# Norms of keys and values handled once for two steps, with a ring of six steps and sums five behind

### What does this kernel compute?

```python
def _gn(v, G=32, eps=1e-5):
    g = v.reshape(B_, G, C_ // G, H_, W_)
    m = jnp.mean(g, axis=(2, 3, 4), keepdims=True)
    s = jnp.var(g, axis=(2, 3, 4), keepdims=True)
    return ((g - m) / jnp.sqrt(s + eps)).reshape(v.shape)

def _layernorm(x, w, b):
    mean = jnp.mean(x, axis=-1, keepdims=True)
    std = jnp.std(x, axis=-1, keepdims=True, ddof=1)
    return (x - mean) / (std + EPS) * w + b

# x: (8, 256, 128, 128); n = 128 * 128 tokens, 16 heads of 16 channels
def _L0_conv_ref(x, w_qkv, b_qkv, kln_w, kln_b, vln_w, vln_b):
    qkv = jnp.einsum('bchw,oc->bhwo', x, w_qkv) + b_qkv
    qkv = qkv.reshape(b, n, HEADS, -1)
    q, k, v = jnp.split(qkv, 3, axis=-1)
    k = _layernorm(k, kln_w, kln_b)
    v = _layernorm(v, vln_w, vln_b)
    kv = jnp.einsum('bnhd,bnhe->bhde', k, v) / n
    out = jnp.einsum('bnhd,bhde->bnhe', q, kv)
    return out.reshape(b, h, w, c).transpose(0, 3, 1, 2)

x = x + _L0_conv_ref(_gn(x), ...)
```

### Which lines change?

The constants `KVS`, `LAG` and `SIGS` go from 5, 4, 3 to 6, 5, 4. The root on ScalarE, eps and product on GpSimd, and the reciprocal on VectorE are each done once for two steps, over twice the elements; the last two steps keep their own way. GpSimd scales the values of step w - 3 in its turn w instead of w - 2. Four small matrices of the end (`m_hi`, `m_lo`, `s_mat`, `t_mat`) have no memory of their own any more but lie in a part of the ring.

```diff
@@ -38,9 +38,9 @@
 ALL = slice(0, GT)
 LAST_TILES = [slice(t, t + 1) for t in range(GT)]
 
-KVS = 5
-LAG = 4
-SIGS = 3
+KVS = 6
+LAG = 5
+SIGS = 4
 YS = 4
 OUTS = 8
 MIX_BANKS = 6
@@ -137,10 +137,6 @@
         g_mat = sb("g_mat", [P, 2, C + 1], fp32)
         l_mat = sb("l_mat", [P, 2, PACK], fp32)
         l_sc = sb("l_sc", [P, 2, PACK], fp32)
-        s_mat = sb("s_mat", [P, 2, P], fp32)
-        t_mat = sb("t_mat", [P, 2, P], fp32)
-        m_hi = sb("m_hi", [P, 2, HALVES, P], fp16)
-        m_lo = sb("m_lo", [P, 2, HALVES, P], fp16)
         stats = sb("stats", [P, HALVES, UNITS, 6], fp32)
         chan = sb("chan", [P, HALVES, 2], fp32)
         dev = sb("dev", [P, HALVES], fp32)
@@ -172,6 +168,10 @@
         first_x = passing[:, 2 * (KVS - 1), :]
 
         o_sb = passing
+        m_hi = passing[:, OUTS, 0:2 * P].bitcast(fp16).rearrange("p (g a c) -> p g a c", g=2, a=HALVES)
+        m_lo = passing[:, OUTS, 2 * P:4 * P].bitcast(fp16).rearrange("p (g a c) -> p g a c", g=2, a=HALVES)
+        s_mat = passing[:, OUTS + 1, 0:2 * P].rearrange("p (g c) -> p g c", g=2)
+        t_mat = passing[:, OUTS + 1, 2 * P:4 * P].rearrange("p (g c) -> p g c", g=2)
 
         at = [0]
 
@@ -428,18 +428,20 @@
                 pool.wait_ge(hi_ready, q + 1)
                 nc.gpsimd.tensor_tensor(y_lo(u, a), ys[:, q % YS, :], y_hi(u, a), ALU.subtract).then_inc(split_ready, 1)
 
-            def sigmas(s):
-                pool.wait_ge(sigma_ready, s + 1)
-                i = s % KVS
-                nc.gpsimd.tensor_tensor(kv[:, i, :, :, J], sigma[:, s % SIGS, :, :],
-                                        eps_h[:, None, :].to_broadcast([P, GT, 2 * HEADS]),
+            def sigmas(b):
+                pool.wait_ge(sigma_ready, b + 1)
+                i, j = 2 * b % KVS, 2 * b % SIGS
+                k_and_v = kv[:, i:i + 2, :, :, J].rearrange("p s t h -> p (s t) h")
+                nc.gpsimd.tensor_tensor(k_and_v, sigma[:, j:j + 2, :, :].rearrange("p s t h -> p (s t) h"),
+                                        eps_h[:, None, :].to_broadcast([P, 2 * GT, 2 * HEADS]),
                                         ALU.add).then_inc(pool_sig, 1)
-                pool.wait_ge(pool_sig, s + 1)
-                nc.gpsimd.tensor_tensor(sig_kv[:, s % SIGS, :, :], kv[:, i, :, 0:HEADS, J],
-                                        kv[:, i, :, HEADS:, J], ALU.mult).then_inc(sig_kv_ready, 1)
+                pool.wait_ge(pool_sig, b + 1)
+                nc.gpsimd.tensor_tensor(sig_kv[:, j:j + 2, :, :].rearrange("p s t h -> p (s t) h"),
+                                        k_and_v[:, :, 0:HEADS], k_and_v[:, :, HEADS:], ALU.mult)\
+                    .then_inc(sig_kv_ready, 1)
 
             def scale_v(s):
-                pool.wait_ge(inv_ready, s + 1)
+                pool.wait_ge(inv_ready, s // 2 + 1)
                 i = s % KVS
                 v = kv[:, i, :, HEADS:, :]
                 nc.gpsimd.tensor_tensor(v, v, sig_kv[:, s % SIGS, :, :, None].to_broadcast([P, GT, HEADS, D]),
@@ -450,13 +452,13 @@
 
             for q in range(len(WINDOW_JOBS), len(WINDOW_JOBS) + PRELUDE):
                 low(q)
-            for w in range(STEPS + 1):
-                for q in jobs_at(w - 1) if w else []:
+            for w in range(STEPS + 2):
+                for q in jobs_at(w - 1) if 0 < w <= STEPS else []:
                     low(q)
-                if w >= 2:
-                    scale_v(w - 2)
-                if 1 <= w < STEPS - 1:
-                    sigmas(w - 1)
+                if w >= 3:
+                    scale_v(w - 3)
+                if w >= 2 and w % 2 == 0 and w < STEPS:
+                    sigmas(w // 2 - 1)
 
         @block.scalar
         def _(act):
@@ -530,6 +532,11 @@
                 nc.scalar.activation(squares_at(s).rearrange("p (t h j) -> p t h j", t=GT, j=J)[:, tiles, :, :],
                                      kv[:, s % KVS, tiles, :, 0:J], ACT.Square).then_inc(squared, 1)
 
+            def roots_of_two(b):
+                act.wait_ge(summed, 2 * b + 2)
+                t = sigma[:, 2 * b % SIGS:2 * b % SIGS + 2, :, :]
+                nc.scalar.activation(t, t, ACT.Sqrt, scale=1.0 / (D - 1)).then_inc(sigma_ready, 1)
+
             def roots(s, tiles=ALL):
                 act.wait_ge(summed, s + 1 + tiles.start)
                 t = sigma[:, s % SIGS, tiles, :]
@@ -581,8 +588,8 @@
                 if w in SCALE_ROWS_AT:
                     scale_rows(*divmod(SCALE_ROWS_AT.index(w), 2))
                 squares(w)
-                if w >= 1:
-                    roots(w - 1)
+                if w >= 2 and w % 2 == 0:
+                    roots_of_two(w // 2 - 1)
                 for q in jobs_at(w):
                     high(q)
             for tiles in LAST_TILES:
@@ -709,9 +716,10 @@
                                   squares_at(s).rearrange("p (t h j) -> p t h j", t=GT, j=J)[:, tiles, :, :],
                                   AX.X, ALU.add).then_inc(summed, 1)
 
-            def invert(s):
-                dve.wait_ge(sig_kv_ready, s + 1)
-                dve.reciprocal(sig_kv[:, s % SIGS, :, :], sig_kv[:, s % SIGS, :, :]).then_inc(inv_ready, 1)
+            def invert(b):
+                dve.wait_ge(sig_kv_ready, b + 1)
+                both = sig_kv[:, 2 * b % SIGS:2 * b % SIGS + 2, :, :]
+                dve.reciprocal(both, both).then_inc(inv_ready, 1)
 
             wide = [P, 2, P // PACK, PACK]
             heads = mask.rearrange("p (k c) -> p k c", c=PACK)[:, None, :, :].to_broadcast(wide)
@@ -790,7 +798,7 @@
             def last_scales(s):
 
                 k_and_v, scale = kv[:, s % KVS, :, :, :], sig_kv[:, s % SIGS, :, :]
-                dve.wait_ge(sigma_ready, s + 1 + (GT - 1 if s == STEPS - 1 else 0))
+                dve.wait_ge(sigma_ready, STEPS // 2 + (GT if s == STEPS - 1 else 0))
                 own(dve.tensor_tensor(k_and_v[:, :, :, J], sigma[:, s % SIGS, :, :],
                                       eps_h[:, None, :].to_broadcast([P, GT, 2 * HEADS]), ALU.add))
                 own(dve.tensor_tensor(scale, k_and_v[:, :, 0:HEADS, J], k_and_v[:, :, HEADS:, J], ALU.mult))
@@ -799,7 +807,7 @@
             def scale_last(tiles):
                 s = STEPS - 1
                 v = kv[:, s % KVS, tiles, HEADS:, :]
-                dve.wait_ge(inv_ready, s + 1)
+                dve.wait_ge(inv_ready, STEPS // 2 + 1)
                 dve.tensor_tensor(v, v, sig_kv[:, s % SIGS, tiles, :, None].to_broadcast(
                     [P, tiles.stop - tiles.start, HEADS, D]), ALU.mult).then_inc(last_scaled, 1)
 
@@ -807,15 +815,15 @@
                 add_bias(w)
                 if w >= 1:
                     sum_squares(w - 1)
-                if w >= 2:
-                    invert(w - 2)
+                if w >= 3 and w % 2 == 1:
+                    invert((w - 3) // 2)
                 if w in CHORE_AT:
                     chore(CHORE_AT.index(w))
 
             for tiles in LAST_TILES:
                 add_bias(STEPS - 1, tiles)
             sum_squares(STEPS - 2)
-            invert(STEPS - 3)
+            invert(STEPS // 2 - 2)
             for tiles in LAST_TILES:
                 sum_squares(STEPS - 1, tiles)
             last_scales(STEPS - 2)
@@ -1008,7 +1016,7 @@
                     pe.matmul(small[:, 4:8], mask, gl_max[:, :], start=True, stop=True).then_inc(setup_scale, 1)
                 if s >= LAG:
                     accumulate(s - LAG)
-            for s, waiting in zip(range(STEPS - LAG, STEPS), (9, 6, 0, 0)):
+            for s, waiting in zip(range(STEPS - LAG, STEPS), (0, 9, 6, 0, 0)):
                 accumulate(s)
                 unread(waiting)
             multiply_t()
```

### Where does the old version spend its time?

How to read it: one execution, slowest core, us unless ns; L and a number is a source line. 1 busy time by engine, 2 the same in 40 slices (tenths; PEclk the granted TensorE clock), 3 DMA queues, 4 the chain that set the end, 5 groups by cost and what they waited for, 6 DMA issues and landing times.

```text
span 350.6 us, 8182 instructions; the slowest of 8 cores (345.5 to 350.6 us)
## 1 busy us (share of the span) xinstructions
PE 321.7 (92%) x3413; PEld 158.4 (45%) x3413; DVE 216.2 (62%) x316; ACT 221.4 (63%) x355; POOL 183.9 (52%) x271
## 2 busy tenths in 40 slices
PE   7294499999999999999999999999989999999996
PEld 6281132334444544454444444444464444444443
DVE  0157989828988988999999999888960000000000
ACT  1011247779986898698887878984503566556655
POOL 1131622326999999999999899998610000000000
PEclk9655599999999999999999999999987999999999
DMA  5899999400001021010000000000002555555555
GB/s 123 231 269 296 336 314 322 185 2 0 3 2 62 4 62 59 5 63 2 2 3 2 2 2 2 4 2 2 4 2 90 209 208 196 197 211 210 197 199 204
DMA packets 16245, 37.57 MB, mean 107 GB/s; under 512 B 1736, under 2 KB 3280, under 8 KB 16208
## 3 DMA queue, kind: packets, MB, share of 16 engines
q1 hardware_dynamic: 15904, 36.71, 31.3%
q10 hardware_dynamic: 304, 0.34, 0.5%
HBM read 20.26 MB, written 16.78 MB: 106 GB/s over the span
## 4 chain that ended last, share of the span: by engine, by line
PE 39%; POOL 35%; DVE 15%; DMA 4%; ACT 3%; issue 2%; ACTq 0%; DVEq 0%
POOL kv L445 14%; POOL xw L429 12%; PE prod L947 5%; PE prod L945 5%; PE prod L946 5%; POOL sig_kv L438 4%; POOL kv L434 4%; DMA tab<-in_tables 4%; DVE stats L612 4%; DVE sigma L708 3%; PE prod L876 3%; DVE kv L702 3%; PE blend L945 3%; PE blend L947 3%; PE blend L946 3%; PE prod L878 2%
## 5 line engine op out<-in xcount | busy, mean ns | idle before, releaser
L530 ACT ACTIVATE sq<-kv 128x960 f32<-128x960 f32 x63 | 63.3, 1004 | 33.4 <-DVE sigma L708 32.8
L876 PE MATMUL prod<-w_hi,xw 128*128 128x480 f16 x224 | 82.8, 370 | 0.8 <-DVE kv L702 0.6
L878 PE MATMUL prod<-w_hi,xw 128*128 128x480 f16 x224 | 82.0, 366 | 0.0
L877 PE MATMUL prod<-w_lo,xw 128*128 128x480 f16 x224 | 82.0, 366 | 0.0
L429 POOL TENSOR_TENSOR xw<-ys,xw 128x512 f16<-128x512 f32 x55 | 64.0, 1163 | 29.3 <-ACT xw L516 29.2
L708 DVE TENSOR_REDUCE sigma<-sq 128x64 f32<-128x960 f32 x63 | 71.9, 1141 | 0.3 <-ACT sq L530 0.3
L445 POOL TENSOR_TENSOR kv<-kv,sig_kv 128x512 f32<-128x512 f32 x63 | 66.8, 1061 | 7.3 <-DVE sig_kv L714 6.5
L702 DVE TENSOR_TENSOR kv<-prod,bias 128x960 f32<-128x960 f32 (+1 forms) x53 | 58.3, 1102 | 2.6 <-PE prod L878 1.9
L547 ACT ACTIVATE kv<-prod,shift,out_scale 128x512 f32<-128x512 f32 (+1 forms) x42 | 32.3, 772 | 21.3 <-PE prod L947 21.3
L612 DVE BATCH_NORM_STATS2 stats<-xw 128x6 f32<-128x512 f32 x55 | 33.5, 677 | 16.6 <-DMA xw<-in_x 16.4
L510 ACT ACTIVATE ys<-xw,y_shift,y_scale 128x512 f32<-128x512 f32 x54 | 43.1, 800 | 0.0
(11 more groups left out here) (171 smaller groups left out, 384.0 us busy)
## 6 DMA issues: line engine op xcount, KB each, us to landing
out<-kv SPq DMA_DIRECT2D x63, 256.0 KB, 2.2
xw<-in_x SPq DMA_DIRECT2D x27, 512.0 KB, 18.1
early<-in_x SPq DMA_DIRECT2D x4, 512.0 KB, 3.4
kv<-in_x SPq DMA_DIRECT2D x3, 512.0 KB, 19.7
early<-in_w_qkv SPq DMA_DIRECT2D x1, 768.0 KB
kv<-in_x SPq DMA_DIRECT2D x3, 256.0 KB, 16.3
xw<-in_x SPq DMA_DIRECT2D x1, 256.0 KB, 17.9
out<-kv SPq DMA_DIRECT2D x2, 128.0 KB, 1.8
```

The costliest lines, as they stand in the source:

```text
L530: nc.scalar.activation(squares_at(s).rearrange("p (t h j) -> p t h j", t=GT, j=J)[:, tiles, :, :], kv[:, s % KVS, tiles, :, 0:J], ACT.Squa ...
L876: pe.matmul(o, hi, w_hi[:, a, :], start=first, stop=False)
L877: pe.matmul(o, hi, w_lo[:, a, :], start=False, stop=False)
L878: return pe.matmul(o, lo, w_hi[:, a, :], start=False, stop=last)
```

### What were the times without the change?

| what | value |
|---|---|
| time, median of three | 349.75 us |
| profiled execution: its time, its span (slowest core) | 352.38 us, 350.6 us |
| busy: TensorE, VectorE, ScalarE, GpSimd | 92%, 62%, 63%, 52% |
| chain that ended last: TensorE, GpSimd, VectorE | 39%, 35%, 15% |
| L429 GpSimd low part, L445 values scaled, mean | 1163 ns, 1061 ns |
| L702 VectorE bias, L708 sum of squares, L714 reciprocal, mean | 1102 ns, 1141 ns, 350 ns |
| L530 ScalarE squares, L536 root | 1004 ns, 240 ns |
| first accumulation (after step 4 was projected) | starts at 89.0 us |
| accumulation after the projection of step 58 | starts at 238.12 us |
| granted TensorE clock, 90 to 240 us | 1.00 |

### What was expected?

GpSimd was taken to bound steps 4 to 58 at 2.76 us each, and TensorE after the change. At most 4.7 us, less about a quarter and 0.2 us, gives 3.4 us gained: 346.3 us, range 344.5 to 349.6 us.

### Faster or slower?

Run time stayed within half a per cent, down by 0.28%.

| | before | after |
|---|---|---|
| time, median of 20 runs | 349.89 us | 348.99 us |
| ratio, 95% interval | | 0.9972 (0.996 to 0.9984) |
| span of the profiled execution, slowest core | 350.6 us | 347.6 us |
| spans of the eight cores, median | 346.8 us | 345.35 us |

What follows compares the result with a forecast made beforehand.

Steps and rivals of the forecast that it cites:

- GpSimd sets the pace, and the pairing takes it below TensorE: Steps 4 to 58 of the projection stage: GpSimd falls from 2.80 to about 2.57 us a step, below TensorE.
- The gain stops at TensorE: Steps 4 to 58: TensorE needs 144.4 us against the present 149.1 us, so 4.7 us gained at most.
- a quarter off the possible gain: Steps 4 to 58: about a quarter of the 4.7 us lost where VectorE's small extra operations hold the loop.
- The burst of the pair costs waits in the loop: Rival, steps 4 to 58: waits at the doubled reciprocal lose 0.1 us a step, 355 us; chance of slower 0.09.
- 0.2 us for a longer tail: End of the projection stage: a longer tail takes 0.2 us off the gain.

### Why was the prediction wrong?

**Main cause, stated outright.** The change makes the 58 steps 3.5 us shorter and the end of the stage, from the last projection to the last accumulation, 3.6 us longer. What remains of the gain, 0.9 us (349.89 to 348.99 us), lies outside these two stretches. The end grew because the norms of steps 60 and 61 were still handled as a pair where nothing is left to overlap. With that last pair handled step by step and everything else as in the change, the time from last projection to last accumulation fell from 10.05 to 6.91 us, and the kernel took 346.63 us beside 350.07 us for the kernel before.

**GpSimd sets the pace, and the pairing takes it below TensorE: right.** I had put a step of GpSimd at 2.80 us and the doubled operations at 0.42 and 0.35 us, 0.84 us a pair with the gap. They took 0.47 and 0.41 us on average, about 0.9 us a pair with the gap. GpSimd's part of the chain that ended last fell from 35% to 3%, and TensorE's rose from 39% to 79%. With the deeper ring alone and single norms, the steps took 158.84 us against 159.12 us, so the gain comes with the pairing and not with the ring by itself. One reading was too simple: the steps were not 2.76 us each. Whole steps took TensorE's 2.92 us before as well, and GpSimd's pace showed as waits of TensorE in seven of the twelve short steps (2.0 to 2.4 us in place of 1.71).

**The gain stops at TensorE: right.** From whole steps of 2.92 us and short ones of 1.71 us, 46 and 12 of them in this stretch, TensorE needs 154.8 us to the next accumulation, or 154.5 us to the start of its last product, which comes 0.29 us earlier. The stretch took 159.12 us before and 155.63 us after. I had taken a quarter off the possible gain for places where VectorE holds the loop; of the possible 4.6 us, 3.5 us came, which is about that quarter. The reason is shown for about half of it: on core 2 the chain of waits runs through VectorE and its small extra operations from 171.6 to 189.1 us, and two steps, one in that stretch and one right behind it (184.8 and 189.7 us), are 0.3 us longer each. For the rest the size is right and the reason not shown.

**The burst of the pair costs waits in the loop: did not happen.** The fear was that VectorE waits at the doubled reciprocal each second step and TensorE then finds its bank unread; it was the strongest way to a slower kernel, at 355 us. VectorE waited 0.5 us in all at the doubled reciprocal between 90 and 238 us, where it had waited 9.8 us for GpSimd's product before, and TensorE waited 0.2 us for VectorE.

**"0.2 us for a longer tail": this is the term that failed.** It was 3.6 us. I had looked at the tail as some more work on GpSimd and not walked through the order of waits on TensorE. The runs split it in three:

| part of the end | us | from |
|---|---|---|
| one accumulation more behind the last projection | 0.4 | deeper ring alone: 6.82 against 6.45 |
| norms of steps 60 and 61 as a pair | 0.9 | fillers moved: 7.73 against 6.82 |
| fillers behind the wait | 2.3 | the change: 10.05 against 7.73 |

Of the 0.9 us, 0.7 us are one product of norms on VectorE, which took 0.92 us beside GpSimd's late scaling of the pair and 0.22 us with the last pair handled step by step. Of the 2.3 us, 0.8 us are there at the full clock too (8.50 against 7.73 us), and the other 1.5 us come with the half clock.

In a steady loop a norm that comes up to a step late costs nothing, as the sums are taken five steps behind the projection. At the end there is no later projection to work on, so the wait for step 60 is seen in full: TensorE idled 3.14 us. The fillers, products whose result nobody reads and which are there to keep its clock, stood behind that wait. So seven of eight cores had their granted clock fall from 1.00 to 0.50, and nine fillers took 3.78 us instead of 2.00 us in front of sums that were ready. On the one core that kept its clock the end took 8.50 us. With 11 fillers in front of the wait and 4 later, and the norms as late as in the change, all cores needed 7.72 to 7.75 us and the kernel took 346.50 us, beside 350.07 us. So either remedy, fillers in front of the wait or the last pair step by step, brings the kernel to the same time within the noise.

What stays open is why one core of eight kept its clock through the same idle time. The traces show that it did, not why. No run has both remedies together, or the pairing without the deeper ring.

### What carries over to other kernels?

Batching two steps of a pipelined loop pays where the engine in front is bound by the number of its instructions, and the gain can be read beforehand as the distance to the next engine. The last batch is a case of its own: it delays its first member by a whole step just where no work is left to cover it, so drain the pipeline step by step. When the order of waits at the end changes, put the filler products where the new wait is, in front of it and not behind it, and check the granted clock of every core there.

### What did the hardware show beyond that?

A small operation of VectorE can take as long as the large one that GpSimd has under way. The product of the last norms, 32 elements from SBUF and SBUF, took 0.21 us when GpSimd was idle (in the kernel before). In the kernel after it fell twice on a scaling of values by GpSimd. Timeline, core 2:

```profile
249.43 2.07 POOL L447 TENSOR_TENSOR kv<-kv,sig_kv 128x512 f32<-128x512 f32 x2 [0.67 <-DVE sig_kv L722]
...
250.64 0.92 DVE L804 TENSOR_TENSOR sig_kv<-kv 128x32 f32<-128x32 f32 x1
...
252.03 1.06 POOL L447 TENSOR_TENSOR kv<-kv,sig_kv 128x512 f32<-128x512 f32 x1 [0.53 <-DVE sig_kv L805]
252.11 1.05 DVE L804 TENSOR_TENSOR sig_kv<-kv 128x32 f32<-128x32 f32 x1
```

It ended at 251.56 and 253.16 us, each time 0.06 to 0.07 us after GpSimd's operation (251.50 and 253.09 us). The first of these, 0.7 us longer than alone, stands before the reciprocal that the scaling of step 62 waits for, and it is most of the 0.9 us that the late norms cost. With the last pair handled singly it took 0.21 to 0.22 us again; the second was 1.05 us in the kernel before too. The Trainium skill, "SBUF — State Buffer", section "SBUF: two separate sides", says that the port pair shared by VectorE and GpSimd is locked for a whole instruction, also against an operation of VectorE with two inputs in SBUF. The two ends agree with that rule; no run here separates it from another cause.
